# Graph attention with routed experts: router logits as eight extra columns of earlier products

**Profile.** One profiled execution on the slowest core, in us unless ns is written; L12 is line 12 of the kernel. 1 busy time (PEld: TensorE's weight loads), 2 busy tenths in 40 slices (PEclk: granted clock), 3 DMA queues, 4 the chain that ended last, 5 costly groups with the idle time before them and its releaser, 6 DMA issues. The chain is left out here.

```text
span 3065.0 us, 53539 instructions
## 1 busy us (share of the span) xinstructions
PE 2717.5 (89%) x12426; PEld 2075.5 (68%) x12426; DVE 2306.2 (75%) x5201; ACT 1956.0 (64%) x5986; POOL 2009.1 (66%) x2023
## 2 busy tenths in 40 slices
PE   8978899888989999999988999988977896599998
PEld 5546676666767667667766767666754564488887
DVE  7759999999999999999999999999973434233333
ACT  1158888888888888888888888888852222222222
POOL 2057777777777777777777777777750244477776
PEclk9989999999999999999999999999985755799999
DMA  5667777777777777777777777777781361444442
GB/s 175 146 181 214 212 212 213 214 212 213 214 211 214 212 214 212 213 213 213 212 213 214 213 214 213 211 212 214 213 145 33 88 126 49 118 67 68 66 67 38
DMA packets 240904, 529.19 MB, mean 173 GB/s; under 512 B 63523, under 2 KB 121622, under 8 KB 240375
## 3 DMA queue, kind: packets, MB, share of 16 engines
q0 software_dynamic: 158576, 464.36, 55.3%
q1 hardware_dynamic: 75383, 54.76, 7.3%
q10 hardware_dynamic: 6672, 6.95, 0.7%
HBM read 485.66 MB, written 43.90 MB: 173 GB/s over the span
## 5 line engine op out<-in xcount | busy, mean ns | idle before, releaser
L724 POOL DMA_INDIRECT a_kv_ring<-kv_table,a_meta x1664 | 1595.2, 959 | 619.4 <-issue 452.9
L871 PE MATMUL a_total<-a_kv_ring,a_onehot 128*128 128x264 f32 x3328 | 945.7, 408 | 161.7 <-DVE a_total L818 147.4
L855 PE MATMUL a_q_edge<-acc,a_onehotT 128*128 x3328 | 895.6, 392 | 37.9 <-DVE a_prod L740 22.9
L871 PEld LDWEIGHTS a_total<-a_kv_ring,a_onehot 128*128 128x128 f32 x3328 | 578.2, 194 | 286.4 <-DVE a_kv_ring L806 170.2
L855 PEld LDWEIGHTS a_q_edge<-acc,a_onehotT 128*128 128x128 f32 x3328 | 588.2, 191 | 237.6 <-issue 175.1
L740 DVE TENSOR_TENSOR a_prod<-a_q_edge,a_kv_ring 128x512 f32<-128x512 f32 x832 | 568.0, 683 | 184.4 <-DVE a_att L749 102.5
L942 ACT ACTIVATE a_onehot<-iota_bf,a_meta 128x128 f32<-128x128 bf16 x1664 | 576.1, 402 | 10.6 <-DMA a_meta<-meta_table 10.6
L806 DVE TENSOR_TENSOR a_kv_ring<-a_p,a_kv_ring 128x512 f32<-128x512 f32 x832 | 563.4, 678 | 18.0 <-ACT a_p L983 17.8
L961 ACT COPY acc<-a_total 128x264 f32 x832 | 314.7, 378 | 391.3 <-PE a_total L871 352.6
L749 DVE TENSOR_REDUCE a_att<-a_prod 128x16 f32<-128x512 f32 x832 | 558.3, 671 | 0.4
L952 ACT ACTIVATE a_onehot<-a_onehot,ones 128x256 f32<-128x256 f32 x832 | 434.2, 522 | 0.1
(11 more groups left out here) (264 smaller groups left out, 2375.0 us busy)
## 6 DMA issues: line engine op xcount, KB each, us to landing
a_kv_ring<-kv_table,a_meta POOLq DMA_INDIRECT x1664, 3.7
kv_table<-p_kv SPq DMA_DIRECT2D x49, 256.0 KB, 2.5
w<-in_W SPq DMA_DIRECT2D x16, 512.0 KB, 4.8
a_begins<-begins_table SPq DMA_DIRECT2D x104, 64.5 KB
n_x<-in_x SPq DMA_DIRECT2D x49, 128.0 KB, 2.8
out<-acc SPq DMA_DIRECT2D x49, 128.0 KB
z_table<-n_z SPq DMA_DIRECT2D x49, 128.0 KB, 4.7
p_x_t<-in_x ACTq DMA_DIRECT2D x6, 896.0 KB, 5.6
```

Of the source, the lines that this page charges most:

```text
L724: pool.indirect_dma_start(kv_ring[:, 2 * slot + u, :], None, d["kv_table"], bass.IndirectOffsetOnAxis(ap=meta[:, c, 2 * n + u:2 * n + u + ...
L855: mm = pe.matmul(q_edge[(c * STEPS + s) % 3][:, u * D:(u + 1) * D], onehotT[:, s % 2, u, :], core.acc[:, bass.ds(blk * W + (W + HEADS), D) ...
L871: mm = pe.matmul(total[:, 0:W], onehot[:, slot, u, :], kv_ring[:, 2 * slot + u, D - HEADS:2 * D], start=False, stop=True, skip_group_check ...
```

**Old kernel.**

| what | value |
|---|---|
| median of 3 runs | 3072.43 us (3066.48 to 3079.42) |
| profiled execution, span | 3066.79 us, 3065.0 us |
| busy PE, DVE, ACT, POOL | 2717.5, 2306.2, 1956.0, 2009.1 us |
| last scatter of places begins | 2616.82 us |
| first gather of the experts | 2632.07 us |
| period of one pair of expert tiles | 7.35 us (2660.61 to 2667.96) |

**Reference program.**

```python
h = layernorm(x)                                   # 6250 nodes x 256
q, k, v = split(h @ W_qkv.T + b_qkv)               # 8 heads x 32
att = (q[dst] * k[src]).sum(-1) * 32 ** -0.5       # 200000 edges, sorted by dst
a = segment_softmax(att, dst)
y = x + segment_sum(a * v[src], dst) @ W_ff.T + b_ff
xn = layernorm(layernorm(y)) * gamma + beta
logits = xn @ Wr + br                              # 8 experts, the best 2, softmax over the 2
out = y + sum_e w_e * (gelu(xn @ W1[e] + b1[e]) @ W2[e] + b2[e])
```

**Patch.** Wr scaled by gamma becomes eight more columns of the q, k, v weights, and W_ff times that becomes eight more columns of the W_ff weights. The logits of x are kept from the prepare stage, those of the attention's part come with each block's projection, and `gate` corrects them by the mean and the deviation of y. The turning of z, its copy and the router's products go. b_ff is copied into PSUM by ScalarE ahead of the projection, which adds to it. Groups are of 4, 4, 5, 6, 8, 11 and 11 blocks. In the experts `turn(T + 1)` stands between the two products.

```diff
-SIZES = (3, 4, 7, 7, 7, 7, 7, 4, 3)
+SIZES = (4, 4, 5, 6, 8, 11, 11)
...
+                    dve.tensor_scalar(core.x_logits[:, n, :], qp[n % 2][:, 3 * D:3 * D + EXPERTS], std[:, n:n + 1], None,
+                                      ALU.mult).then_inc(s["x_logits"], 1)
...
+                def router_rows():
+                    dve.wait_ge(router_in, 16 * (1 + KC))
+                    for k in range(KC):
+                        ins = dve.tensor_scalar(wqkvT[:, k, 3 * D:], wr_raw[:, k, :], core.gamma[:, k:k + 1], None, ALU.mult)
+                    ins.then_inc(routed, 1)
...
+                def x_parts(t):
+                    lo, hi = t * SB, (t + 1) * SB
+                    then(dve.tensor_tensor(bias_x[:, :, :], mv[:, lo:hi, 0].unsqueeze(2).to_broadcast([P, SB, EXPERTS]),
+                                           core.wr_sums[:, :].unsqueeze(1).to_broadcast([P, SB, EXPERTS]), ALU.mult))
+                    then(dve.tensor_tensor(bias_x[:, :, :], bias_x[:, :, :],
+                                           moved[:, :].unsqueeze(1).to_broadcast([P, SB, EXPERTS]), ALU.add))
+                    dve.wait_ge(s["x_logits"], hi)
+                    then(dve.tensor_tensor(core.x_logits[:, lo:hi, :], core.x_logits[:, lo:hi, :], bias_x[:, :, :], ALU.add))
...
-                    for lo, hi in ((0, 512), (512, 768)):
+                    for lo, hi in ((0, 512), (512, 3 * D + EXPERTS)):
...
+                def router_products():
+                    pe.wait_ge(spread_done, 1)
+                    pe.wait_ge(counted, 1)
...
+        def rows_at(step):
+
+            return [n for t in range(GROUPS_OF) for n in range(FIRST_OF[t], LAST_OF[t] + 1)
+                    if LAST_OF[t] + 2 + (n - FIRST_OF[t]) // 2 == step]
+
+        def gates_at(step):
+            return [t for t in range(GROUPS_OF) if LAST_OF[t] + 2 == step]
...
-                    dve.tensor_tensor(y_at(n), yp[n % 2][:, 0:D], x_t[:, n % XSLOTS, :], ALU.add).then_inc(s["y1"], 1)
+                    dve.tensor_tensor(raw_at(n, n + 1)[:, 0, :], yp[n % 2][:, 0:EXPERTS], core.x_logits[:, n, :], ALU.add)
+                    dve.tensor_tensor(y_at(n), yp[n % 2][:, EXPERTS:W], x_t[:, n % XSLOTS, :], ALU.add
+                                      ).then_inc(s["y1"], 1)
...
+                    then(dve.tensor_tensor(key[:, 0:g, :], over_experts(mv[:, lo:hi, 0]), over_blocks(core.wr_sums[:, :]),
+                                           ALU.mult))
+                    then(dve.tensor_tensor(left[:, 0:g, :], raw_at(lo, hi), key[:, 0:g, :], ALU.subtract))
+                    then(dve.tensor_tensor(key[:, 0:g, :], left[:, 0:g, :], over_experts(rstd[:, lo:hi]), ALU.mult))
+                    then(dve.tensor_tensor(logits[:, 0:g, :], key[:, 0:g, :], over_blocks(core.br[:, :]), ALU.add))
...
+                def biases(n):
+                    act.wait_ge(s["y1"], n - 1)
+                    act.copy(yp[n % 2][:, 0:W], core.b_ff[:, :]).then_inc(s["bias"], 1)
...
+                    if n + 2 < BLOCKS:
+                        biases(n + 2)
...
                 def project(n):
                     pe.wait_ge(s["oT"], n + 1)
                     if n >= 2:
-                        pe.wait_ge(s["y1"], n - 1)
+                        pe.wait_ge(s["bias"], n - 1)
                     for k in range(KC):
-                        pe.matmul(yp[n % 2][:, 0:D], oT[:, n % 3, k, :], core.wffT[:, k, :], start=(k == 0), stop=False)
-                    pe.matmul(yp[n % 2][:, 0:D], core.ones[0:1, :], core.b_ff[:, :], start=False, stop=True
-                              ).then_inc(s["yp"], 1)
+                        mm = pe.matmul(yp[n % 2][:, 0:W], oT[:, n % 3, k, :], core.wffT[:, k, :], start=False,
+                                       stop=(k == KC - 1), skip_group_check=True)
+                    mm.then_inc(s["yp"], 1)
...
                     with pe.Fori(lo, hi) as T:
-                        turn(T + 1)
                         pe.wait_ge(xnT_done, T + 1)
...
                             mm.then_inc(hp_done, 1)
+                        turn(T + 1)
                         for half in range(2):
```

More of the change, by code:

```diff
@@ L122, in phase_prepare @@
         w_rows = sb("p_w_rows", [P, 4 * KC, D], F32)
-        wqkvT = sb("p_wqkvT", [P, KC, 3 * D], F32)
+        wqkvT = sb("p_wqkvT", [P, KC, 3 * D + EXPERTS], F32)
         b_qkv = sb("p_b_qkv", [P, 3 * D], F32)
@@ L126, in phase_prepare @@
         stats = sb("p_stats", [P, 2, SB, 6], F32)
-        mv = sb("p_mv", [P, 2, SB, 2], F32)
-        std = sb("p_std", [P, 2, SB], F32)
+        mv = sb("p_mv", [P, BLOCKS, 2], F32)
+        std = sb("p_std", [P, BLOCKS], F32)
+        wr_raw = sb("p_wr", [P, KC, EXPERTS], F32)
+        br_raw = sb("p_br", [P, EXPERTS], F32)
+        b_ff = sb("p_b_ff", [P, KC], F32)
+        b1_rows = sb("p_b1_rows", [EXPERTS * HC, P], F32)
+        spread = sb("p_spread", [P, 2, KC, P], F32)
+        moved = sb("p_moved", [P, EXPERTS], F32)
+        bias_x = sb("p_bias_x", [P, SB, EXPERTS], F32)
         rstd = sb("p_rstd", [P, 2, SB], F32)
@@ L175, in phase_prepare @@
         empty = sb("p_empty", [P, COLUMNS, 2], I32)
-        emptied = core.sem("p_emptied")
+        emptied, router_in, routed, spread_done, sums_done, counted = (core.sem("p_" + n) for n in (
+            "emptied", "router_in", "routed", "spread", "sums", "counted"))
+        SMALL = 4 + 2 * KC
         tp = [ps(f"p_tp{i}", [P, 512], F32) for i in range(2)]
@@ L204, in ff_chunk @@
             c, k = n // KC, n % KC
-            return w_rows[:, 3 * KC + c, k * P:(k + 1) * P], core.wffT[:, k, c * P:(c + 1) * P]
+            return w_rows[:, 3 * KC + c, k * P:(k + 1) * P], core.wffT[:, k, EXPERTS + c * P:EXPERTS + (c + 1) * P]
         def turned(n):
@@ L257, in small_inputs @@
                                  ).then_inc(small_in, 16)
[L258 to L262, removed]
+                    sp.dma_start(core.b_ff[:, EXPERTS:], d["b_ff"].partition_broadcast(P)).then_inc(small_in, 16)
+                    sp.dma_start(br_raw[:, :], d["br"].partition_broadcast(P)).then_inc(small_in, 16)
+                    sp.dma_start(b1_rows[:, :], d["b1"].rearrange("e (c p) -> (e c) p", p=P)).then_inc(small_in, 16)
                     for k in range(KC):
-                        for tile, name in ((core.gamma, "gamma"), (core.beta, "beta")):
+                        for tile, name in ((core.beta, "beta"), (b_ff, "b_ff")):
                             sp.dma_start(tile[:, k:k + 1], d[name][k * P:(k + 1) * P].rearrange("(p a) -> p a", a=1)
@@ L273, in _ @@
                              ).then_inc(x_in[0], 16)
+                sp.dma_start(wr_raw[:, :, :], d["Wr"].rearrange("(k p) e -> p k e", p=P)).then_inc(router_in, 16)
+                for k in range(KC):
+                    sp.dma_start(core.gamma[:, k:k + 1], d["gamma"][k * P:(k + 1) * P].rearrange("(p a) -> p a", a=1)
+                                 ).then_inc(router_in, 16)
                 dst_first = d["edges"][:, P:P + 1]
@@ L283, in _ @@
                     sp.dma_start(d["kv_table"][n * P:(n + 1) * P, :], kv[:, n % SB, :]).then_inc(kv_out[n % SB], 16)
-                    if n == 7:
+                    if n == 4:
                         small_inputs()
@@ L293, in _ @@
                 sp.wait_ge(ends_in, 48)
-                sp.wait_ge(small_in, 16 * (5 + 2 * KC))
+                sp.wait_ge(small_in, 16 * SMALL)
                 for j in range(SB):
@@ new lines, in spread_biases, with router_sums @@
+                def spread_biases():
+                    dve.wait_ge(small_in, 16 * SMALL)
+                    dve.memset(core.b_ff[:, 0:EXPERTS], 0.0)
+                    for k in range(KC):
+                        dve.tensor_scalar(spread[:, 0, k, :], core.ones[:, :], b_ff[:, k:k + 1], None, ALU.mult)
+                        ins = dve.tensor_scalar(spread[:, 1, k, :], core.ones[:, :], core.beta[:, k:k + 1], None, ALU.mult)
+                    ins.then_inc(spread_done, 1)
+                def router_sums():
+                    dve.wait_ge(sums_done, 1)
+                    dve.tensor_copy(core.wr_sums[:, :], sums_ps[:, 64:72])
+                    dve.tensor_copy(moved[:, :], sums_ps[:, 72:80])
+                    dve.tensor_tensor(core.br[:, :], sums_ps[:, 80:88], br_raw[:, :], ALU.add)
+                    dve.tensor_copy(core.wffT[:, :, 0:EXPERTS],
+                                    sums_ps[:, 96:96 + KC * EXPERTS].rearrange("p (k e) -> p k e", k=KC))
+                    then(dve.tensor_copy(core.b1[:, :], sums_ps[:, 128:128 + EXPERTS * HC]))
@@ L357, in group_sizes @@
                     dve.wait_ge(cnt_ps, 1)
-                    then(dve.tensor_scalar(T[:, :], sums_ps[:, 0:NB1], -1.0, 0.0, ALU.add, ALU.max))
+                    dve.tensor_scalar(T[:, :], sums_ps[:, 0:NB1], -1.0, 0.0, ALU.add, ALU.max).then_inc(counted, 1)
+                    dve.wait_ge(counted, 1)
                     then(dve.tensor_tensor(size[:, :], T[:, 1:NB1], T[:, 0:BLOCKS], ALU.subtract))
@@ L474, in _ @@
```

(142 more changed lines are left out.)

28 lines of the change are left out of this document (7 added, 21 removed).

**Effect.** The edit saved 2.8% of the run time.

The changed kernel takes 2982.88 us (2980.87 to 2990.84, four runs) where the kernel before takes 3070.43 us: a ratio of 0.9716, interval 0.9687 to 0.9744, or 87.5 us less. The profiled execution of the changed kernel is the slowest of its four, at 2990.84 us and a span of 2989.0 us, 76.0 us under the 3065.0 us of before.

A forecast was written before the change was run, and what follows sets the result against it. TensorE was taken to bound the node stage, where the change acts most. From 3072 us: node stage -61, tail -5, experts -4, prepare +6, giving 3008 us, range 2990 to 3030.

The forecast's parts named there:

- What bounds the stage: Node stage: TensorE sets the pace, 38.22 of 40 us busy at a granted clock of 0.52.
- The length of a block: Node stage: 4.6 us a block falls to 3.3 us at low clock, 2.2 at high, 3.0 mean, 148 us.
- The work taken away: Node stage: some 118 us of bias, router and z-turning work leaves TensorE over 49 blocks; about 61 us saved.
- The gates: Node stage: seven gates hold TensorE about 2 us each, bringing the stage from 148 to 163 us.
- The tail: After the last block: scatters 1.27 us apart end after about 37 us in place of 42; 5 us saved.
- The experts: Experts: products fill the pair's 7.35 us period; the moved turn only spares the first pair a wait, 4 us saved.
- The prepare stage: Prepare stage: a VectorE operation of about 0.16 us per block, plus one-off products and sums, costs about 6 us.
- The strongest other side: Node stage: ScalarE and VectorE chains keep 4.6 us a block, prepare grows 20 us, giving 3083 us; slower given 0.02.

**Why the prediction had the direction and missed the size.**

The main cause of the 87.5 us is a product of a single row. The kernel before added b_ff by a matmul of 1 row and 256 columns for each block; with such products in the loop, TensorE's granted clock was at its low level of 1.2 GHz for most of the node stage (0.62 of full speed over 140 us). Replacing that product alone, in the kernel before, by one of 128 rows and the same columns took it from 3060.81 to 2999.57 us (0.9795, 0.9777 to 0.9812) and the stage's granted clock from 0.62 to 0.92. In the changed kernel a one-row product put back costs 70 us (3053.28 us, clock 0.50), and the same product over 128 rows costs nothing (2979.58 us, clock 0.87 to 0.91).

Point by point. The stage is the time from the first to the last y of the node stage, and a plain block is one that no gate delays; a gate is VectorE's choice of experts for a group of blocks.

- **What bounds the stage.** The prediction named TensorE, busy 38 of 40 us at a clock of 0.52. Right, but it took that clock for a condition of the stage. It was in the main an effect of one of the products to be removed. The 0.52 was also one window of 40 us; over 140 us the kernel before had 124.77 us busy at 0.62.
- **The length of a block: the step that failed.** The forecast put a block at 3.3 us at the low clock, 2.2 us at the high one and 3.0 us in the mean, 148 us in all, so about three quarters of the blocks at the low clock; it didn't say what would keep them there. The trace shows 3.02 and 1.84 us, and the 36 plain blocks average 2.36 us, about half of them at the high clock; 48 such steps are 113 us. So the term was too large by about 35 us. An estimate from these numbers parts it: with the forecast's share of low clock and the measured lengths the mean would be 2.70 us, so about half of the error is the length at either level and half the share of the low clock. The lengths were too long since the turning and the copy behind a projection took 1.10 us at the low clock (3.02 less 1.92 us) and not 1.34 us; the 2.2 us had no sum behind it.
- **The work taken away.** It counted 118 us of products for bias, router and turning of z as one kind of thing and gave back 61 us of it. Its direction held; its split did not. With the router's products and the turning of z put back (55.6 us) the kernel took 2979.74 us, nothing lost: TensorE had idle time in the new stage (95.89 of 140 us busy), and with that work its clock went from 0.68 to 0.89. The bias product, some 50 us over 49 blocks by its row of before, was worth 70 us.
- **The gates.** Seven that hold TensorE about 2 us each were foreseen, 14 us. Six fall inside the stage, and a gate's step with the short one behind it takes 8.3 to 9.9 us where two plain blocks take 4.7 us: 3.6 to 5.1 us each, about 25 us. This term was too small and hid a part of the error on the blocks. (148 and 14 make 162 us; the forecast wrote 163.) The stage took 137.8 us, some 25 us less, which is as much as the forecast of the whole missed by.
- **The tail.** 37 us from the last block to the last scatter in place of 42 were foreseen, 37.8 in place of 41.1 us measured. Right. But the group sizes are no gain: with the groups of before the tail is 20.3 us and the kernel took 2973.42 us, an interval (0.9675 to 0.9725) that overlaps that of the changed kernel (0.9687 to 0.9744).
- **The experts.** 4 us were expected from turning the next pair between the two products. The first product indeed starts 7.6 us after the first gather and not 12.7 us, but from the first gather to the end it is 432.4 us after 432.9. The gain is given back: 1.3 us by the time the first outputs are out of PSUM, 0.75 us from the first to the last pair of outputs, and 2.5 us after them (12.24 us in place of 9.73 us). That last stretch is 12.2 to 12.3 us in all seven executions with the new order and 9.7 us in both with the old one. The step was read as a gain at the start with no look at what ends last.
- **The prepare stage.** 6 us more were foreseen. The first gather of k and v comes 6.9 us later in the profiled execution, and 3.0 to 3.4 us later in three other executions with the same prepare stage (173.7 to 174.1 us against 170.7 us). The kernel before with the 128-row product reached it at 168.8 us, so 2 us may be spread. Right in kind; its size is not settled.
- **The strongest other side**, a chain of copies, gates and rows that keeps a block at 4.6 us with the clock low, did not come. A clock that stays low throughout came only with the one-row product put back in the changed kernel: 4.38 us a block.

The Trainium skill, in "TensorE: Matmul & The Clock Gate", section "What's actually happening", says that the slow clock is the default state and that activity releases it, by how busy the engine has been. The traces agree with the two levels, and with a fall after a stretch with little work (1.00 of 5 us busy during a gate, then 0.52). The changed kernel with the one-row product put back shows that busy in the profile's sense is not enough: 35.89 of 40 us at a clock of 0.50. Where the two differ the measurement decides.

What stays open: how many rows a product must have, and whether its load or the product itself counts, neither of which was tried; and the remaining some 24 us between the kernel before with a 128-row product and the changed kernel (ratios 0.9795 and 0.9716), of which the traces show that they lie in the node stage and its tail (200.5 against 175.6 us from first y to last scatter) but which no run splits into router work and gate timing at the high clock.

**What to carry to other kernels.**

Before TensorE's work in a stage is costed, ask why its granted clock is what it is: here a stage that was busy nine tenths of the time at 0.50 had a cause that could be removed. Look for products with one row, such as a bias added through a row of ones; give them 128 rows (the identity against a spread bias, or zeros in the other rows), which costs no more columns, or let an idle engine write the bias into PSUM. Work taken from an engine with a floating clock need not be worth its busy time: here 55.6 us of router's work were worth nothing and some 50 us of bias products were worth 70.

**What the runs showed of the hardware.**

- Beside projections and turnings alone, a one-row product of 264 columns each block kept the granted clock at 0.50 over 200 us with TensorE busy 34.8 to 35.9 of 40 us; with 128 rows and the same columns it was 0.87 to 0.91. With 127 of the 128 rows zero it was 0.92 over 140 us: rows addressed, not values.
- With the router's products and the turning of z, all of 128 rows, as extra work beside the one-row product, the clock was 0.61 and not 0.50 over the same 140 us, and the time the same within the spread of the runs (3058.15 and 3053.28 us).
- The same extra work without the one-row product raised the clock from 0.68 to 0.89 and left the time as it was (2979.74 us beside 2982.88 us).
- ScalarE's copy of a bias into PSUM (0.38 us) with products that add to it works here, behind two products that wrote the same PSUM tiles ahead of the loop. It saves 0.44 us a block on TensorE at the high clock (1.84 us in place of 2.28 us), but the kernel with the 128-row product was as fast.
